# First layer's block with longer queue distances and scales on ScalarE; token norm moved into the table stages of layers 2 and 3

## The diff under test

The steps of the first layer's block move to other queue distances, on all engines. `blocks_at(g, n)` is true at the step that lies n steps behind the last pick of a block of four tiles, so a larger n is a later step. ScalarE takes two output scales, GpSimd a negation, a product and the order of its start. In layers 2 and 3 the norm is no block of its own any more: its statistics and scaling stand in VectorE's queue of the table stage, its transposes in TensorE's, and the weights have two semaphores in place of one.

```diff
 # attention(), layers 2 and 3
-        norm(nc, m, f"n{at.layer}_att", m.x, 1e-5, m.xn, m.xt, sync=lambda sp: load_attention_weights(sp, a, at, weights))
         attention_tables(nc, m, a, at, keysT, values, weights)
...
+    for w, name, arrived in ((wk, "WkT", qk_in), (wq, "WqT", qk_in), (wv, "WvT", vo_in), (wo, "Wo", vo_in)):
+        sp.dma_start(w[:].rearrange("d h c -> d (h c)"), a[f"{at.prefix}_{name}"]).then_inc(arrived, 16)
 # attention_tables()
+        def turn_after(n):
+            t, late = divmod(n - 1, len(products) // 4)
+            return t if late == 0 and t < BLOCKS else None
...
+            @block.sync
+            def _(sp):
+                load_attention_weights(sp, a, at, weights)
 # TensorE
+                def turn_tiles(t):
+                    pe.wait_ge(normed, PER_BLOCK * (t + 1))
+                    if t >= 2:
+                        pe.wait_ge(xt_kept, t - 1)
+                    for j in range(PER_BLOCK):
+                        mm = pe.transpose(ps_w[:, t % 2, j * PART:(j + 1) * PART], m.xn[:, t * PER_BLOCK + j, :], m.ident[:])
+                    mm.then_inc(turned, 1)
-                pe.wait_ge(w_in, 64)
+                pe.wait_ge(qk_in, 32)
-                for g in range(GROUPS):
+                for g in range(GROUPS + 1):
...
+                    if g < GROUPS:
                         for h in range(4 * g, 4 * g + 4):
-                            mm = pe.matmul(out(h), head(w1, h), head(w2, h), start=True, stop=True)
+                            mm = pe.matmul(qk_out(h), head(wk, h), head(wq, h), start=True, stop=True)
+                    if g:
+                        for h in range(4 * g - 4, 4 * g):
+                            mm = pe.matmul(vo_out(h), head(wv, h), head(wo, h), start=True, stop=True)
...
                     mm.then_inc(v_ready, 1)
+                    if n == 0:
+                        pe.wait_ge(vo_kept, GROUPS)
+                    if turn_after(n) is not None:
+                        turn_tiles(turn_after(n))
 # VectorE
+                for i in range(TILES):
+                    c.did(dve.bn_stats(stats[:, i, :], m.x[:, i, :]))
...
+                dve.tensor_scalar(sd[:], moments[:, :, 1], 1e-5, None, ALU.add).then_inc(var_done, 1)
                 dve.wait_ge(bias_in, 16)
...
+                for h in range(H):
+                    low_keys(h)
+                    for i in range(h * TILES // H, (h + 1) * TILES // H):
+                        dve.tensor_scalar(m.xn[:, i, :], m.x[:, i, :], moments[:, i, 0:1], rstd[:, i:i + 1],
+                                          ALU.subtract, ALU.mult).then_inc(normed, 1)
...
                 for t in range(BLOCKS):
...
+                    keep_turned(t)
 # layer0_attention(), steps: old distance -> new, by engine
 # TensorE: forward from r 0 of tile i - 3 to r 3 of i - 2; kernel steps 19..23 -> 20..24
-                    for offset in (10, 11):        # backward
+                    for offset in (14, 15):
-                    b = blocks_at(g, 16)           # turn_normed; up 17 -> 25, down 18 -> 26, 19 -> 27
+                    b = blocks_at(g, 24)
-                    b = blocks_at(g, 20)           # turn_y
+                    b = blocks_at(g, 29)
 # ScalarE: deviation 13 -> 21, normalise 15 -> 22, znT 16 -> 24, gelu 17, 18 -> 26, 27, y 19 -> 28
+                for n, name in enumerate(("out_g", "out_b")):
+                    nc.scalar.activation(gain[:, n, :], m.row(name), ACT.Copy, scale=m.gate[:, 0:1]).then_inc(gain_scaled, 1)
 # VectorE
-                dve.tensor_scalar(gain[:, 0, :], m.row("out_g"), m.gate[:, 0:1], None, ALU.mult).then_inc(gain_scaled, 1)
-                dve.tensor_scalar(gain[:, 1, :], m.row("out_b"), m.gate[:, 0:1], None, ALU.mult).then_inc(gain_scaled, 1)
...
-                    if r == 0:
-                        c.wait_for(highest)
-                        dve.tensor_scalar(less[:, at, :], top[:, at, :, 0], -L0_SCALE, None, ALU.mult).then_inc(less_ready, 1)
-                    dve.tensor_scalar(mom[:, :, 0], mom[:, :, 0], -1.0, None, ALU.mult).then_inc(done, 1)
-                    if g == 9:
-                        tt(csin[:], csin[:], across(c2, COARSE), ALU.mult)
-                    b = blocks_at(g, 12)           # scaled <- the backward transform
+                    b = blocks_at(g, 16)
-                    b = blocks_at(g, 13)           # first moments; their reciprocal 14 -> 21
+                    b = blocks_at(g, 19)
-                    b = blocks_at(g, 20)           # z <- turned feed-forward; second moments 21 -> 31
+                    b = blocks_at(g, 30)
 # GpSimd: yr, yi 9 -> 11, z 8 -> 12, z + scaled 12 -> 18, steepness 14 -> 22, add_out 32 -> 40 (last block 25 -> 35)
+                def lessen(i):
+                    pool.wait_ge(first_out, H * (i + 1))
+                    if i >= 2:
+                        pool.wait_ge(e_rest_done, i - 1)
+                    pool.tensor_tensor(less[:, i % 2, :], top[:, i % 2, :, 0], flat[:, 1, :], ALU.mult).then_inc(less_ready, 1)
...
+                    if g == 8:
+                        pool.wait_ge(c2_ready, 1)
+                        pool.wait_ge(state_act, 5)
+                        pool.tensor_tensor(csin[:], csin[:], across(c2, COARSE), ALU.mult).then_inc(csin_scaled, 1)
 # GpSimd's start: the denominators den and the gains g1, g2 come before the first mask and before cang
-    END = ROUNDS * TILES + 32
+    END = ROUNDS * TILES + 42
```

More of the change, by code:

```diff
@@ L855, in attention_tables @@
         bias_scaled, bias_added, k_high = sem("bias_scaled"), sem("bias_added"), sem("k_high")
+        stats, moments = sb("stats", [PART, TILES, 6]), sb("moments", [PART, TILES, 2])
+        sd, rstd = sb("sd", [PART, TILES]), sb("rstd", [PART, TILES])
+        norm_steps, var_done, sd_done, normed, turned, xt_kept = (sem(n) for n in ("norm_steps", "var_done", "sd_done", "normed", "turned", "xt_kept"))
         if HP == 1:
@@ L932, in high_keys @@
                     nc.scalar.activation(high, src, ACT.Copy).then_inc(k_high, 1)
-                for g in range(GROUPS):
+                act.wait_ge(var_done, 1)
+                nc.scalar.activation(sd[:], sd[:], ACT.Sqrt).then_inc(sd_done, 1)
+                for g in range(GROUPS + 1):
                     act.wait_ge(w_ready, g + 1)
[L936 to L941, removed]
+                    if g < GROUPS:
+                        nc.scalar.activation(heads4(qk, g % 2), four(0), ACT.Copy,
+                                             scale=at.scale).then_inc(qk_kept, 1)
+                    if g:
+                        nc.scalar.activation(heads4(vo, g - 1), four(1), ACT.Copy,
+                                             scale=m.gate[0:CDIM, at.layer:at.layer + 1]).then_inc(vo_kept, 1)
+                    if g < GROUPS:
+                        for h in range(4 * g, 4 * g + 4):
+                            high_keys(h)
                 for n, (g, q) in enumerate(products):
@@ L955, in _ @@
             def _(pool):
+                for s in m.stale:
+                    pool.sem_clear(s)
                 if G > 1:
@@ L962, in _, with low_keys, keep_turned @@
             def _(dve):
+                c = Chain(dve, norm_steps)
+                def low_keys(h):
+                    src, high, low = of_head(ps_k[:, h % 3, :, 0:HALFKEYS], h)
+                    dve.wait_ge(k_high, h + 1)
+                    dve.tensor_tensor(low, src, high, ALU.subtract).then_inc(k_kept, 1)
+                def keep_turned(t):
+                    dve.wait_ge(turned, t + 1)
+                    dve.tensor_copy(m.xt[:, t * BLOCK:(t + 1) * BLOCK], ps_w[:, t % 2, :]).then_inc(xt_kept, 1)
+                for i in range(TILES):
+                    c.did(dve.bn_stats(stats[:, i, :], m.x[:, i, :]))
+                c.wait()
+                for i in range(TILES):
+                    c.did(dve.bn_aggr(moments[:, i, :], stats[:, i, :]))
+                c.wait()
+                dve.tensor_scalar(sd[:], moments[:, :, 1], 1e-5, None, ALU.add).then_inc(var_done, 1)
                 dve.wait_ge(bias_in, 16)
                 dve.tensor_scalar(bias[:], bias[:], m.gate[:, at.layer:at.layer + 1], None, ALU.mult).then_inc(bias_scaled, 1)
+                dve.wait_ge(sd_done, 1)
+                c.did(dve.reciprocal(rstd[:], sd[:]))
+                c.wait()
+                for h in range(H):
[3 more added lines that the diff above has]
+                                          ALU.subtract, ALU.mult).then_inc(normed, 1)
+                dve.wait_ge(normed, TILES)
                 dve.wait_ge(bias_scaled, 1)
@@ L968, in _ @@
                     dve.tensor_tensor(rows, rows, bias[:].unsqueeze(1).to_broadcast([PART, PER_BLOCK, DIM]), ALU.add).then_inc(bias_added, 1)
[L969 to L972, removed]
+                    keep_turned(t)
+    m.release_stale(nc)
 def attention_tokens(nc, m, at, keysT, values):
@@ L1761, in layer0_attention @@
```

(124 more changed lines are left out.)

65 lines of the change are left out of this document (29 added, 36 removed).

## The computation

```python
# layer 0's block, on xn = layernorm(x)
scores = einsum(Q, K) / sqrt(32); scores = where(mask, scores, -inf)     # 4 heads x 154 keys
topv, topi = top_k(scores, 32); probs = softmax(topv)                    # per token and head
c_t = (attn.mean(heads) @ V) * text_mask                                 # 64 of ctx -> FiLM
x = layernorm(xn) * (1 + gate * scale_in) + gate * shift_in
y = s4d(x)                          # state-space kernel K from log_dt, A, C; convolution by FFT
y = y * (1 + gate * scale_out) + gate * shift_out
xt = xn + y; h = gelu(layernorm(xt) @ W1 + b1) @ W2 + b2
out = layernorm(xt + h) * g_out + b_out;   x = x + tanh(g_xattn[0]) * out
# layers 2 and 3: attention of layernorm(x) over ctx, 16 heads x 64 and 8 heads x 128
out = softmax(q k^T * s) v @ Wo + bo;      x = x + tanh(g_xattn[l]) * out
```

## Where the time went without the edit

| what | before |
|---|---|
| median time of 3 runs | 2049.74 us |
| profiled execution: own time / its span | 2054.8 us / 2053.0 us |
| PE busy, share of the span | 1726.3 us, 84% |
| DVE busy | 1320.1 us, 64% |
| ACT busy | 849.5 us, 41% |
| POOL busy | 298.6 us, 15% |
| PE busy, tenths, slices 1 to 8 (51.3 us each) | 5 2 7 7 8 7 5 3 |
| DVE busy, tenths, slices 1 to 8 | 5 9 7 7 7 5 1 6 |
| granted TensorE clock, tenths, slices 1 to 8 | 8 5 8 9 8 8 8 5 |

### Profiler output for the unedited kernel

One profiled execution on the slowest core, in us unless ns is written; L12 is line 12 of the kernel. 1 busy time (PEld: TensorE's weight loads), 2 busy tenths in 40 slices (PEclk: granted clock), 3 DMA queues, 4 the chain that ended last, 5 costly groups with the idle time before them and its releaser, 6 DMA issues. The chain is left out here.

```text
span 2053.0 us, 29911 instructions
## 1 busy us (share of the span) xinstructions
PE 1726.3 (84%) x9382; PEld 1325.4 (65%) x9382; DVE 1320.1 (64%) x3596; ACT 849.5 (41%) x2043; POOL 298.6 (15%) x297
## 2 busy tenths in 40 slices
PE   5277875359949999799995899999799999959998
PEld 2165654238836665488884566666599999946664
DVE  5977751657855663627776666765588888855553
ACT  3645553232224444445554333322433333345443
POOL 3275561010020000014445000000000000020000
PEclk8589888579979999999997999999899999979999
DMA  3000000000048789100004754751100000031111
GB/s 101 0 12 1 1 1 0 10 4 0 0 124 152 154 159 153 53 1 0 0 0 139 156 118 79 137 123 44 38 1 0 0 0 0 0 109 42 41 39 40
DMA packets 58243, 104.29 MB, mean 51 GB/s; under 512 B 9247, under 2 KB 13447, under 8 KB 58152
## 3 DMA queue, kind: packets, MB, share of 16 engines
q1 hardware_dynamic: 56872, 101.61, 22.2%
q10 hardware_dynamic: 1280, 1.59, 0.3%
HBM read 100.75 MB, written 2.42 MB: 50 GB/s over the span
## 5 line engine op out<-in xcount | busy, mean ns | idle before, releaser
L487 PE MATMUL L_ffn_ps_acc<-L_ffn_hidden,L_ffn_down 128*128 128x512 f32 x792 | 407.9, 599 | 19.9 <-ACT L_ffn_hidden L545 10.1
L261 PE MATMUL L_ffn_ps_h<-L_ffn_x_high,L_ffn_up_high 128*128 128x512 f32 x528 | 365.2, 692 | 0.0
L1084 ACT ACTIVATE L_xattn_prob<-L_xattn_ps_s,L_xattn_less 128x154 f32<-128x154 f32 (+1 forms) x394 | 200.0, 516 | 297.7 <-DVE L_xattn_share L1126 211.1
L1050 PE MATMUL L_xattn_ps_o<-L_xattn_values,L_xattn_probT 128*128 128x128 f32 (+3 forms) x1920 | 245.7, 275 | 0.0
L1050 PEld LDWEIGHTS L_xattn_ps_o<-L_xattn_values,L_xattn_probT 128*128 128x128 f32 (+1 forms) x1920 | 229.5, 192 | 0.0
L1114 DVE TENSOR_REDUCE L_xattn_less<-L_xattn_ps_s 128x1 f32<-128x616 f32 (+1 forms) x198 | 158.0, 798 | 95.2 <-PE L_xattn_ps_s L263 95.2
L262 PE MATMUL L_ffn_ps_h<-L_ffn_x_low,L_ffn_up_high 128*128 128x512 f32 x528 | 211.6, 401 | 0.0
L263 PE MATMUL L_ffn_ps_h<-L_ffn_x_high,L_ffn_up_low 128*128 128x512 f32 x528 | 210.8, 399 | 0.0
L487 PEld LDWEIGHTS L_ffn_ps_acc<-L_ffn_hidden,L_ffn_down 128*128 128x128 f32 x792 | 146.9, 191 | 60.2 <-issue 25.4
L261 PEld LDWEIGHTS L_ffn_ps_h<-L_ffn_x_high,L_ffn_up_high 128*128 128x128 f32 x528 | 102.0, 193 | 101.6 <-issue 84.1
L262 PEld LDWEIGHTS L_ffn_ps_h<-L_ffn_x_low,L_ffn_up_high 128*128 128x128 f32 x528 | 101.9, 193 | 98.3 <-issue 91.5
(11 more groups left out here) (434 smaller groups left out, 3253.8 us busy)
## 6 DMA issues: line engine op xcount, KB each, us to landing
L_ffn_share<-L_ffn_shares SPq DMA_DIRECT2D x128, 512.0 KB, 14.9
L_ffn_up<-L_ffn_ups SPq DMA_DIRECT2D x16, 512.0 KB, 6.1
L_ffn_share<-L_ffn_shares SPq DMA_DIRECT2D x32, 256.0 KB, 3.6
L_ffn_down<-L_ffn_downs SPq DMA_DIRECT2D x8, 512.0 KB, 8.3
L_ffn_down<-L_ffn_downs SPq DMA_DIRECT2D x8, 256.0 KB, 5.6
l_cos<-dft_cos SPq DMA_DIRECT2D x1, 1024.0 KB, 6.0
l_sin<-dft_sin SPq DMA_DIRECT2D x1, 1024.0 KB, 7.9
L_ffn_shares<-L_ffn_share_T ACTq DMA_DIRECT2D x8, 128.0 KB, 2.4
```

The source lines that it names most:

```text
L261: pe.matmul(out, w_high, x_high, start=True, stop=False)
L487: pe.matmul(ps_acc[:], down[:, c, :], hidden[:, n % HIDDEN, :], start=(c == 0), stop=(c == N - 1 and kind != "gelu")).then_inc(hid_used, 1)
L1050: mm = pe.matmul(ps_o[:, 0:DIM], probT[0:rows, k % 2, c, :], v, start=(G == 1 or u == 0) and c == 0, stop=(G == 1 or u == U - 1) and c == ...
L1084: ins = nc.scalar.activation(out, scores, ACT.Exp, bias=less[:, k % 2, g:g + 1], accum_out=total[:, k % 2, g:g + 1])
```

## A guess before measuring

The prediction took the order of VectorE's queue to bound the first layer's block. Its terms, 27 + 6 + 9 + 6 = 48 us off 2049.7, gave 2002 us, between 1978 and 2027.

## Measured

The kernel now needs 1.6% less time.

After the change the kernel takes 2015.78 us, median of 4 runs (2012.94 to 2019.13), against 2049.4 us for the kernel before beside it. The ratio is 0.9835, with a 95% interval of 0.9818 to 0.9853: 33.6 us faster by the medians, where 48 us was forecast.

A forecast was written before the change was run, and what follows sets the result against it.

The forecast's parts named there:

- The distances: First layer's block: steps four and ten queue steps later take 27 us of about 33 us of VectorE's waits between picks.
- The output scales off VectorE: Before the first pick: one scale held VectorE for 9.28 us; taking the scales off it counts 6 us.
- the next operation may meet the same hold: VectorE behind the output scales: the reason given for counting only 6 us of the 9.28 us.
- The negation, one product and the early denominators: First layer, VectorE: these two operations and the early wait for the denominators leave, an estimate of 9 us more.
- A block should settle near 48 us: First layer: TensorE, already about three quarters busy, limits a block of four tiles near 48 us, from 58.3 us.
- The drain: First layer up to 359.67 us: left as it is; blocks sit further behind, but tile 15 no longer queues behind a feed-forward.
- the strongest way to the other side: First layer: in-order engines wait elsewhere and two blocks drain after the last pick, ending at 2058 us; slower given 0.03.
- The norms in the table stages: Layers 2 and 3: first product some 6 us earlier, transposes cost about 3 us in a TensorE-bound stretch: 3 us net, twice.

## Afterwards

### Why the gain came as forecast in kind, and was 14.4 us smaller

**What happened.** The main cause of the 33.6 us is the longer queue distances in the first layer, by which the steps of a block of four tiles stand further behind that block's picks of top keys. With the distances alone the kernel took 2028.25 us, 21.2 us less than before; with the moved operations alone it took 9.5 us less, and with the norms alone 5.1 us less. The distances work as the prediction said: VectorE takes its instructions in order, and between its first pick and its last it had stood 32.7 us before results of the backward transform and the feed-forward. That is 8.5 us after the change, and the stretches from the products of one block to those of the next shrink from 56.5 and 58.2 to 44.6 and 49.5 us.

**The distances, forecast to win 27 of 33 us of waits: right in kind, too large.** The two waits did lose 24.2 us in the whole change, and 26.8 us with the distances alone, nearly the 27 that was written down. The step that failed was to count the vanished waits as time. With the distances alone the way from the first pick to the last became 25.0 us shorter, the first layer's end came 23.7 us earlier and the runs became 21.2 us shorter (15 to 23 by the interval). VectorE got to its next request sooner than GpSimd could serve it: the wait for the totals of the exponentials grew from 3.0 to 10.7 us. That the way still lost 25.0 us is in part luck, as smaller waits that nobody had counted lost 4.9 us. In the whole change the wait for the totals is 12.5 us, and the norm's deviation adds 6.0. The timelines of the kernel after show the chain behind one of these waits (start, duration, and in brackets the idle time before and what ended it). ScalarE:

```profile
202.46 0.69 ACT L2144 ACTIVATE l_hidden<-l_ps,col_vectors 128x512 f32<-128x512 f32 x1 [1.03 <-PE l_ps L1956]
203.17 1.28 ACT L2087 ACT_TABLE_LOAD   x1
204.46 0.42 ACT L2087 ACTIVATE l_e_all<-l_score,l_less 128x154 f32<-128x154 f32 x1
...
207.32 0.41 ACT L2094 ACTIVATE l_e_rest<-l_rest,l_less 128x154 f32<-128x154 f32 x1
```

GpSimd:

```profile
207.90 1.49 POOL L2456 TENSOR_TENSOR l_left<-l_e_all,l_e_rest 128x616 f32<-128x616 f32 x1 [3.84 <-ACT l_e_rest L2094]
209.34 0.20 POOL L2459 TENSOR_TENSOR l_total<-l_t_all,l_t_rest 128x4 f32<-128x4 f32 x1
```

VectorE:

```profile
209.58 0.18 DVE L2279 RECIPROCAL l_inverse<-l_total 128x4 f32<-128x4 f32 x1 [3.89 <-POOL l_total L2459]
```

The feed-forward's last gelu waits for TensorE, the exponentials wait for the gelu and for a table load of 1.28 us, GpSimd waits 3.84 us for the exponentials, and VectorE 3.89 us for GpSimd, before a reciprocal of 0.18 us. Of the three waits that make the 12.5 us, two (3.89 and 4.98 us) stand behind a feed-forward like this; the third, 3.59 us, comes ahead of the first feed-forward. Two runs tested this chain. Asking for the reciprocal one step later took the wait for the totals from 12.5 to 4.5 us and won nothing (2021.69 us against 2015.78), as the wait for the feed-forward rose from 1.9 to 10.2. Leaving out the feed-forward's nonlinearity, and with it the table loads, took 5.2 us off the same waits, all of it off the two behind a feed-forward, and the first layer ended 6.7 us earlier in the trace. The runs took 2007.31 us against 2015.78, with intervals that touch. So what limits the loop now is partly real work on ScalarE ahead of the exponentials. How much of the remaining waits TensorE sets was not tried.

**The output scales off VectorE, forecast to be worth 6 of their 9.28 us: wrong.** With the scales put back on VectorE in the changed kernel it took 2014.88 us, no different from 2015.78. The 9.28 us of a 128x128 operation was not work: the operation just before it, of the same shape, took 0.19 us. From the timelines of the kernel before, VectorE with the wait for the denominators (5.14 us) and the first scale:

```profile
41.39 0.23 DVE L2270 TENSOR_SCALAR l_y<-l_y 128x128 f32<-128x128 f32 x1 [5.14 <-POOL l_y L2428]
...
42.52 0.19 DVE L2272 TENSOR_SCALAR l_gain<-row_vectors,gate 128x128 f32<-128x128 f32 x1
```

and GpSimd beside the second scale:

```profile
42.98 3.77 POOL L2446 TENSOR_TENSOR l_angle<-l_znT,l_consts 128x1024 f32<-128x1024 f32 x2
46.72 1.36 POOL L2375 TENSOR_TENSOR l_score<-l_score,l_masked 128x616 f32<-128x616 f32 x1
48.05 3.77 POOL L2446 TENSOR_TENSOR l_angle<-l_znT,l_consts 128x1024 f32<-128x1024 f32 x2
```

The second scale began at 42.62 and ended at 51.90 us, when the last of these (51.82) was over: a hold while GpSimd ran large operations. With the scales put back, 2.80 and 1.94 us long, each again ended 0.1 us after an operation of GpSimd. So the hold is read from times that agree; no run took GpSimd's operations away. The picks behind the scales met no such hold: after the change the replacements beside such operations keep their 0.30 us. But the next large operations of VectorE pay. The product that makes l_csin took 2.29 us before; in the timeline of after, VectorE:

```profile
43.37 1.66 DVE L2283 TENSOR_SCALAR l_coarse<-l_cang 128x2048 f32<-128x2048 f32 x1
45.06 4.03 DVE L2284 SCALAR_TENSOR_TENSOR l_csin<-l_coarse,l_cang 128x2048 f32<-128x2048 f32 x1
...
87.33 3.77 DVE L2249 TENSOR_TENSOR l_ccos<-l_ccos,l_zn 128x2048 f32<-128x2048 f32 x1
```

and GpSimd beside it:

```profile
43.91 1.18 POOL L2450 TENSOR_TENSOR l_less<-l_top,l_flat 128x4 f32<-128x4 f32 x1
...
46.91 3.43 POOL L2444 TENSOR_TENSOR l_score<-l_score,l_masked 128x616 f32<-128x616 f32 x1
...
85.27 3.68 POOL L2555 TENSOR_TENSOR l_csin<-l_csin,l_zn 128x2048 f32<-128x2048 f32 x1 [4.98 <-issue]
```

VectorE's operation at 87.33 us ended at 91.10: GpSimd's was over at 88.95, and 2.28 us, what the same product took before, make up the rest but for 0.1. That is the possibility the prediction named itself ("the next operation may meet the same hold") and priced at a third of the hold; it took nearly the whole. The four operations that make l_csin and l_ccos take 11.7 us in the kernel after (7.0 before), the eight on l_fine 11.1 (9.1) and the product at 87.33 us 3.77 (2.28): 8.1 us more, where the hold had cost 9.1. Other work that moved to GpSimd has a share in these. The Trainium skill, page "SBUF — State Buffer", section "Who interferes with whom", says that a VectorE instruction with two SBUF inputs contends with a GpSimd instruction that reads SBUF, while one with a single SBUF input, outside the two-port modes, does not. The trace agrees: 4.03 against 2.29 us for the first kind beside GpSimd, 0.30 us unchanged for the replacements. The scale itself and l_coarse (1.66 against 1.21 us) have one large input and were held all the same; that fits the sentence only if they ran in a two-port mode, which no row here shows.

**The negation, one product and the early denominators, forecast at 9 us: together with the scales 15 forecast, 9.5 measured.** The 9 was an estimate without rows. With the moved operations alone the first pick started 14.3 us earlier, nearly the 15 forecast, but the way from first to last pick became 2.3 us longer. Two rows of the kernel before make up the 14.3 us: the scale's 9.28 us, and the wait for the denominators, 5.14 us before the first pick, which is gone after. The negation and the product come later, and no row shows what they won by themselves. The win at the start is then given back in part. In the whole change the stretch from the first pick to block 0's products takes 109.0 us, 105.4 before and 102.4 with the distances alone. VectorE is busy for 93.0 us of it, 89.4 with the distances alone, though operations were taken off it; its large operations run beside GpSimd's there. On top of the distances the moves make the first pick 12.7 us earlier and the first layer's end only 5.1 us (332.60 against 337.70).

**A block should settle near 48 us, limited by TensorE: the number right, the limit not shown.** The stretches between the products of neighbouring blocks are 44.6 and 49.5 us. The windows, from the products of block 1 to those of block 2, show PE, PEld, DVE, ACT and POOL busy and then the granted clock of TensorE, for before:

```profile
213.78:271.93 58.15, 45.20 (x217) 34.05 (x216) 41.74 (x226) 32.79 (x100) 33.43 (x41) 0.82 0.00 1
```

and for after:

```profile
193.00:242.52 49.52, 41.21 (x210) 29.49 (x209) 39.22 (x221) 31.99 (x97) 32.00 (x45) 0.90 0.00 1
```

VectorE is 79% busy now (39.2 of 49.5 us), 72% before, and TensorE 83%, 78% before. The granted clock is 0.90 in the mean of this stretch against 0.82, and TensorE needs 4 us less for nearly as many matmuls. No run separates what the higher clock adds to the shorter waits, and none shows that TensorE sets the block: the wait that was tested ends on ScalarE.

**The drain, forecast to stay: right.** The steps after the last pick take 68.5 us in place of 66.9. So the strongest way to the other side, the loop's gain lost to two blocks draining (2058 us), did not come about.

**The norms in the table stages, forecast at 3 us net twice: right.** The first product starts 5.9 us sooner after the first weight load (4.7 us in place of 10.6), as forecast. The gain is 5.1 us by the runs with the norms alone, 4.5 and 1.8 us by the two table stages in the traces of the whole change. The second is smaller than forecast.

**The sum.** 48 us forecast, 33.6 measured, 14.4 missing: 5.8 from the distances (27 against 21.2), 5.5 from the moves with the scales (15 against 9.5), 0.9 from the norms, and 2.2 because the parts together win less than the parts alone add up to. These shares are differences of medians, each uncertain by 3 to 4 us, so the 2.2 lies within the noise. The traces of the first layer, one execution each, show that loss more sharply: its end comes 23.7 us earlier with the distances alone, 11.9 with the moved operations alone and 28.8 with both, 6.8 less than the sum. Why the two parts collide was not tried by itself.

### What to carry to other kernels

When a step in an in-order queue is moved later, price it by the wait that comes next, not by the wait that vanishes: here 24.2 us of VectorE's waits went at two places and 15.5 us came at two others. Moving the new wait later too only pushed it on (12.5 to 4.5 us at one place, 1.9 to 10.2 at another); taking work off ScalarE, where two of the three new waits end, shortened the first layer by 6.7 us. And a small operation with a long duration, 9.28 us beside a twin of 0.19, is worth a look at the other engines: here it was held, and taking it away could win only what the operations behind it didn't pay instead. Changes that win alone also need not add up: the moved operations ended the first layer 11.9 us earlier by themselves and 5.1 us on top of the distances.

### What the runs showed of the hardware

A hold of VectorE by GpSimd showed as busy time, not as idle time before the operation. One hold lasted through five GpSimd operations in a row, from 42.98 to 51.82 us; with another order of GpSimd's work the same scales got through after one operation each (2.80 and 1.94 us). It went both ways: GpSimd's operation on 128x4 took 1.18 us beside a VectorE operation on 128x2048, and 0.20 us elsewhere; its masked score took 3.43 us, and 1.39 elsewhere.

A change of ScalarE's function table cost 1.28 us in the queue and nothing more that the rows show: the load at 203.17 us began 0.02 us after the gelu's end, and the exponential started at 204.46. The Trainium skill, page "ScalarE: Activation LUTs", section "What ACT_TABLE_LOAD costs", gives 1283 ns for the load, which the rows bear out, and about 1380 ns more for a drain, which they don't show here.
